# Seven block products in place of eight for adjacency times state, with a new order on ScalarE and VectorE

## The chip, the cores and the metric

The kernel runs on one core of a Trainium2 chip. The metric is the device time of one execution in microseconds; the median of three runs of the kernel before is 1438.47 us (1438.08 to 1440.51).

## What is computed

Eight graphs of 1024 nodes with 256 features go through two layers. The first is attention over the adjacency; the second is a gated recurrence of three steps. Each layer's result is added to its input and normalised.

```python
e = leaky_relu(s1[:, :, None] + s2[:, None, :]) * mask          # first layer
h_prime = softmax(e, axis=2) @ h
x = layernorm(x + elu(h_prime + beta * h))
...
for _ in range(3):                                              # second layer, from h = x
    a = einsum('nm,bmd->bnd', adj, h)                           # in_mat and out_mat are both adj
    z = sigmoid(lin([a, a], w3) + lin(h, u3)); r = sigmoid(lin([a, a], w4) + lin(h, u3))
    hv = tanh(lin([a, a], w5) + lin(r * h, u5))
    h = (1 - z) * h + z * hv
x = layernorm(x + h)
```

The adjacency is 0 or 1. To keep float32 accuracy, each factor of a product is split in a high part that TensorE's fp32r type holds and the low rest.

## The kernel before

`attention_part` does the first layer, eight graphs one after the other, in steps `it` of 128 rows. In the last graph (`following` is false) it also turns the adjacency and the gates' weights (`turn_operand` on TensorE, `operand_hi` L513 on ScalarE), and VectorE takes the maximum of the adjacency's low bits, tile by tile (`beyond_high` L715), reduces it and has TensorE turn it at step 7: `adj_rest` tells the engines whether the adjacency is exact in fp32r. If it is (it is for these inputs), the recurrence has two products, high and low state times the adjacency, in place of three.

`gated_part` does the recurrence. Two graphs at a time are a pair; a turn is one step of one of them, so a pair has six turns and the four pairs 24 (n = 0 to 23, n = 6 x pair + j). State s of a pair is stepped in turns j with j % 2 = s. Turns j = 0 and j = 5 are changing turns: a graph ends or begins there. Turns 1 to 4 are inner, and in the first three pairs each of them also carries two units: quarters of a later graph whose first layer's end (elu, residual, normalisation) is done beside the recurrence.

One turn on TensorE (`turn` L1174), in this order: `neighbours` (L1106), adjacency times state, 4 banks of 8 tiles, high and low, 64 matmuls of 512 columns; `update` (L1144), state times U3 and neighbours times W3, 48; `reset_gate` (L1157) and `candidate_neighbours` for the first half; `reset_gate` for the second half; `candidate_reset` (L1169, reset state times U5) for the first half; then both for the second half: 184 matmuls of 512 columns in all. Between them ScalarE takes the high parts out of PSUM (`neighbours_hi` L1233) and does the tanh of the gates (`update`, `reset_gate`, `candidate`), and VectorE the low parts (`neighbours_lo` L1342), the products with the reset gate (L1406) and the new state (`new_state` L1419, three steps for each quarter of it).

The new state has to be turned for the next product of the same graph, two turns later. VectorE turns blocks of 32 x 32 (`turn_state` L1400), and SP brings the blocks to their partitions with 16 transfers of 64 KB (`bring_back` L992); ScalarE and VectorE then split the rows into high and low part (`state_hi` L1239, `state_lo` L1388). In a changing turn the rows land elsewhere, and VectorE adds the residual and normalises (`add_residual` L1439, `result_norm` L1447, `result_scale` L1461); SP stores the result and loads the next graph's.

Each engine runs its list of instructions in order; semaphores hold it where it needs another's result. The order in `turn` of ScalarE (L1299) and VectorE (L1497) is written out by hand. SP's order is in its `turn` (L1034): rows, residual, `bring_back`, next state, saves of the units, store of the result, loads of the next turn's units.

## Time and profile before

| | |
|---|---|
| median of 3 runs | 1438.47 us |
| profiled execution | 1440.37 us |
| its span | 1438.6 us |
| TensorE (PE) busy | 97% |
| VectorE (DVE) busy | 73% |
| ScalarE (ACT) busy | 50% |
| mean granted clock of TensorE | 0.992 |

The recurrence's first matmul starts at 388.07 us, and its 24 turns take most of the span. Matmuls overlap, so a matmul's own duration (some 0.39 us) is longer than the step from one to the next; steps are read from stretches of many. A group's line number is that of the instruction, which can stand in a helper (L1136 is every gate product).

### The profile page before, as it was taken

The numbers are of one execution on the slowest core, as the hardware profiler recorded it, in microseconds if no ns is written. First come the engines' busy times: TensorE is split into PE (matmuls) and PEld (weight loads), VectorE is DVE, ScalarE is ACT, GpSimd is POOL, SyncE is SP. The second block draws the span as 40 slices with busy tenths as digits, with TensorE's granted clock in tenths as the row PEclk, the third lists the DMA queues.
The fourth block names the chain that finished last, engine by engine and source line by source line (L and its number), as shares of the span: only waits on it lengthen the run. The fifth ranks groups of instructions, "written<-read, shape, count | busy, mean of one in ns | idle before, by whom it ended". The sixth has DMA issues, their size and how long they took to land.

```text
span 1438.6 us, 19553 instructions
## 1 busy us (share of the span) xinstructions
PE 1400.6 (97%) x7255; PEld 1175.0 (82%) x7255; DVE 1044.4 (73%) x2084; ACT 717.9 (50%) x1127; POOL 46.6 (3%) x45
## 2 busy tenths in 40 slices
PE   7999999999899999999999999999999999999995
PEld 6999999998778777778777778777778777778774
DVE  5799989889547776667786667786666776544666
ACT  5988877787444443434443443343444333344322
POOL 0000000000000000000000000000000000000000
PEclk8999999999999999999999999999999999999998
DMA  6122111111323313343413233432224252001222
GB/s 219 31 89 89 59 45 60 60 45 60 115 61 89 81 44 81 98 129 82 130 41 79 74 103 80 126 102 75 75 72 118 59 147 59 19 12 30 59 55 63
DMA packets 110271, 111.94 MB, mean 78 GB/s; under 512 B 35936, under 2 KB 98144, under 8 KB 108256
## 3 DMA queue, kind: packets, MB, share of 16 engines
q1 hardware_dynamic: 109248, 109.88, 27.1%
q8 instruction: 60, 0.98, 0.3%
q10 hardware_dynamic: 928, 0.79, 0.2%
q14 instruction: 35, 0.29, 0.1%
HBM read 55.06 MB, written 31.46 MB: 60 GB/s over the span
## 4 chain that ended last, share of the span: by engine, by line
PE 86%; DVE 9%; issue 2%; ACT 2%; DMA 1%; POOL 0%; POOLq 0%; SPq 0%; DVEq 0%; ACTq 0%
PE upper L1136 28%; PE lower L1118 25%; PE lower L1136 18%; PE upper L392 7%; PE upper L349 3%; PE lower L359 2%; DVE logits L611 2%; DVE logits L605 1%; DVE pT_lo L599 1%; ACT logits L482 1%; PE lower L370 1%; DMA x_in<-in_x_dram 1%; ACT pT_hi L498 0%; DVE adjT_hi L588 0%; PE upper L330 0%
## 5 line engine op out<-in xcount | busy, mean ns | idle before, releaser
L1118 PE MATMUL lower<-adjT_hi,state_hi 128*128 128x512 f32 x768 | 302.7, 394 | 1.7 <-issue 1.7
L1118 PE MATMUL lower<-adjT_hi,state_lo 128*128 128x512 f32 x768 | 302.8, 394 | 0.0
L1411 DVE SCALAR_TENSOR_TENSOR reset<-reset,adj_rows 128x512 f32<-128x512 f32 x96 | 66.5, 693 | 168.6 <-ACT reset L1273 168.6
L1118 PEld LDWEIGHTS lower<-adjT_hi,state_hi 128*128 128x128 f32 x768 | 143.7, 187 | 37.4 <-issue 2.0
L1118 PEld LDWEIGHTS lower<-adjT_hi,state_lo 128*128 128x128 f32 x768 | 143.7, 187 | 35.5
L1237 ACT ACTIVATE aT_hi<-lower 128x512 fp32r<-128x512 f32 x96 | 57.2, 596 | 209.2 <-PE lower L1118 209.2
L1136 PE MATMUL upper<-aT_lo,gate_hi 128*128 128x512 f32 x384 | 151.8, 395 | 0.0
L1136 PE MATMUL upper<-aT_hi,gate_hi 128*128 128x512 f32 x384 | 151.7, 395 | 0.0
L1136 PE MATMUL upper<-aT_hi,gate_lo 128*128 128x512 f32 x384 | 151.7, 395 | 0.0
L1292 ACT ACTIVATE cand<-lower,bias 128x512 f32<-128x512 f32 x96 | 66.2, 689 | 138.1 <-DVE adj_rows L1430 103.9
L1263 ACT ACTIVATE adj_rows<-upper,bias 128x512 f32<-128x512 f32 x96 | 66.1, 688 | 133.1 <-PE upper L1136 130.3
L1346 DVE TENSOR_TENSOR aT_lo<-lower,aT_hi 128x512 fp32r<-128x512 f32 x96 | 64.0, 686 | 74.1 <-ACT aT_hi L1237 74.1
L1273 ACT ACTIVATE reset<-upper,bias 128x512 f32<-128x512 f32 x96 | 66.1, 688 | 102.1 <-PE upper L1136 102.1
L1416 DVE TENSOR_TENSOR reset_lo<-reset,reset_hi 128x512 fp32r<-128x512 f32 x96 | 64.1, 689 | 65.4 <-ACT reset_hi L1283 63.0
L392 PE MATMUL upper<-adjT_hi,pT_hi 128*128 128x256 f32 x512 | 94.8, 284 | 1.3 <-DVE pT_lo L599 1.0
L498 ACT ACTIVATE pT_hi<-lower 128x1024 fp32r<-128x1024 f32 x64 | 65.7, 1027 | 50.8 <-PE lower L359 50.6
L605 DVE SCALAR_TENSOR_TENSOR logits<-logits 128x1024 f32<-128x1024 f32 x64 | 77.6, 1213 | 18.1 <-ACT logits L482 18.1
L1136 PEld LDWEIGHTS upper<-aT_hi,gate_lo 128*128 128x128 f32 x384 | 71.9, 187 | 17.7
L1136 PEld LDWEIGHTS upper<-aT_hi,gate_hi 128*128 128x128 f32 x384 | 72.1, 188 | 17.5
L1136 PEld LDWEIGHTS upper<-aT_lo,gate_hi 128*128 128x128 f32 x384 | 72.0, 187 | 17.5
L392 PEld LDWEIGHTS upper<-adjT_hi,pT_hi 128*128 128x128 f32 x512 | 80.0, 188 | 4.4 <-DVE pT_lo L599 2.0
L611 DVE CUSTOM_DVE_ANT_0 logits<-logits,adj_rows 128x1024 f32<-128x1024 f32 x64 | 77.9, 1218 | 0.4
...
## 6 DMA issues: line engine op xcount, KB each, us to landing
state_rows<-late_rows SPq DMA_DIRECT2D x256, 64.0 KB, 2.0
...
```

The source lines that it names most:

```text
L392: last = nc.tensor.matmul(mix_bank[it % 2][:, 0:FEAT], w, m, start=(n == 0), stop=(n == len(prods) - 1), skip_group_check=True)
L498: nc.scalar.activation(pT_hi[it % 2][:, :, :], pT_bank[it % 2], ACT.Copy).then_inc(pT_hi_ready, 1)
L605: nc.vector.scalar_tensor_tensor(out=s, in0=s, scalar=SLOPE, in1=s, op0=ALU.mult, op1=ALU.max).then_inc(leaky, 1)
L611: nc.vector.tensor_tensor_reduce(logits[it % 2][:, :], logits[it % 2][:, :], adj_rows[:, it, :], 1.0, LOWEST, ALU.mult, ALU.max, row_max[: ...
L1118: last = nc.tensor.matmul(lower[q][:, :], w, m, start=(i == 0), stop=(i == len(prods) - 1))
L1136: last = nc.tensor.matmul(bank_, w, m, start=(start and i == 0), stop=(stop and i == len(prods) - 1), skip_group_check=True)
L1263: nc.scalar.activation(z_tanh[:, o, half(c)], upper[q][:, :], ACT.Tanh, bias=bias[:, 0, o:o + 1], scale=0.5).then_inc(z_ready, 1)
L1273: nc.scalar.activation(reset[:, o, :], upper[q][:, :], ACT.Tanh, bias=bias[:, 1, o:o + 1], scale=0.5).then_inc(r_ready, 1)
L1292: nc.scalar.activation(cand[:, o, :], lower[q][:, :], ACT.Tanh, bias=bias[:, 2, o:o + 1]).then_inc(cand_ready, 1)
L1346: nc.vector.tensor_tensor(aT_lo[:, f, half(c)], lower[q][:, :], f32(aT_hi[:, f, half(c)]), ALU.subtract).then_inc(aT_lo_ready, 1)
L1411: nc.vector.scalar_tensor_tensor(out=reset[:, o, :], in0=reset[:, o, :], scalar=1.0, in1=hT[s][:, o, half(c)], op0=ALU.add, op1=ALU.mult). ...
L1416: nc.vector.tensor_tensor(reset_lo[:, o, :], reset[:, o, :], f32(reset_hi[:, o, :]), ALU.subtract).then_inc(reset_lo_ready, 1)
```

## The change

From turn 1 on the adjacency product is done by blocks. The state (features by nodes) is cut in 2 x 2 blocks A11 to A22 and the turned adjacency in B11 to B22; with S1 = A21 + A22, S2 = S1 - A11, S3 = A21 - A11, S4 = A12 - S2 and T1 = B12 - B11, T2 = B22 - T1, T3 = B12 - B22, T4 = B21 - T2 seven block products give the four blocks of the result, by way of the sums U2, U3, C22, C21 and C12. Turn 0 stays as it was. Each product is 4 tiles, high and low: 8 matmuls of 512 columns.

- TensorE: `seven_products` in place of `neighbours`, with one quarter of U3 (`own_part`) ahead of the last product; U3's other quarters come ahead of all of W3.
- VectorE: the five sums (`add_first`, `add_third`, `add_product`) from PSUM, the four combinations of the state (`combine`), the low parts of seven blocks in place of four (`parts_lo`); the four T are made once, ahead of turn 0 (`mix_adjacency`, into the space of the adjacency's low part). The scaling of units and results moves to ScalarE (`unit_scale`, `result_scale`); VectorE makes its bias (`unit_shift`, `result_shift`).
- ScalarE: keeps the first product (`keep_first`), high parts of the sums and of seven blocks (`rows_hi`, `combined_hi`), the scalings.
- The order in a turn on ScalarE and VectorE is new, with one for j = 1, one for j = 2 to 4 and one for changing turns. The second half of the state is turned in the next turn, behind the sums, and both halves use one buffer (`turn_state` waits for the other half's transfers). In changing turns `bring_back` waits for "S1 T1", since S1 and S2 lie where the rows land.
- The test of the adjacency is for 0 or 1: VectorE makes (a - 1) a in one of two buffers (`bit_product`), ScalarE sums its absolute value (`bit_sum`), tile by tile.

A second network, `all_products`, does the same for an adjacency that is not 0 or 1; it isn't run here. The gates' products are unchanged. The core of the diff, blank lines left out:

```diff
+    def bits_at(it):
+        return [t for t in range(NT) if it == (t * 3) // 4]
...
+        def bit_sum(t):
+            act.wait_ge(bits_ready, t + 1)
+            nc.scalar.activation(bit_products[t % 2], bit_products[t % 2], ACT.Abs,
+                                 accum_out=rest_bits[:, t:t + 1]).then_inc(bits_summed, 1)
...
+                    for t in bits_at(it - 1):
+                        bit_sum(t)
...
-        def beyond_high(t):
-            nc.vector.tensor_reduce(rest_bits[:, t:t + 1], adj_rows[:, t, :].bitcast(mybir.dt.uint16)[:, 0::2],
-                                    mybir.AxisListType.X, ALU.max).then_inc(bits_ready, 1)
+        def bit_product(t):
+            if t < 2:
+                for g in range(2):
+                    dve.wait_ge(stored[g], 32)
+                    dve.wait_ge(x1_turned_ready, 4)
+            else:
+                dve.wait_ge(bits_summed, t - 1)
+            nc.vector.scalar_tensor_tensor(out=bit_products[t % 2], in0=adj_rows[:, t, :], scalar=1.0, in1=adj_rows[:, t, :],
+                                           op0=ALU.subtract, op1=ALU.mult).then_inc(bits_ready, 1)
...
+                dve.wait_ge(bits_summed, NT)
...
+    SEVEN = ("A11 B11", "S2 T2", "S1 T1", "A12 B21", "S3 T3", "A22 T4", "S4 B22")
+    SUMS = ("U2", "U3", "C22", "C21", "C12")
+    PLAIN, COMBINED = ("A22", "A11", "A12"), ("S1", "S3", "S2", "S4")
+    STATE_PARTS = PLAIN + ("S3", "S4", "S1", "S2")
...
+                sp.wait_ge(product_done, product(n, "S1 T1"))
...
+            def seven_products(n):
+                def multiply(which, bank, fresh_bank):
+                    l, r = which.split()
+                    for m in range(GROUP):
+                        for part, v in ((h_hi, 0), (h_lo, 1)):
+                            last = nc.tensor.matmul(lower[bank][:, :], left(part, v, l)[:, m, :], right(r)[:, m, :],
+                                                    start=(fresh_bank and m == 0 and part is h_hi),
+                                                    stop=(m == GROUP - 1 and part is h_lo), skip_group_check=True)
+                    last.then_inc(product_done, 1)
+                pe.wait_ge(h_lo_ready, part_ready_at(n - 1, "A11"))
+                pe.wait_ge(cand_ready, 4 * n - 4 + 1)
+                multiply("A11 B11", 0, True)
+                pe.wait_ge(cand_ready, 4 * n - 4 + 2)
+                pe.wait_ge(mixes_ready, 4)
+                pe.wait_ge(h_lo_ready, part_ready_at(n - 1, "S2"))
+                multiply("S2 T2", 1, True)
+                pe.wait_ge(cand_ready, 4 * n - 4 + 3)
+                multiply("S1 T1", 2, True)
+                pe.wait_ge(first_kept, n)
+                multiply("A12 B21", 0, False)
+                pe.wait_ge(sum_ready, summed(n, "U2"))
+                multiply("S3 T3", 1, False)
+                pe.wait_ge(cand_ready, 4 * n - 4 + 4)
+                multiply("A22 T4", 3, True)
+                own_part(n, 0)
+                pe.wait_ge(h_lo_ready, part_ready_at(n - 1, "S4"))
+                pe.wait_ge(sum_ready, summed(n, "C22"))
+                multiply("S4 B22", 2, False)
...
+            def own_part(n, q):
+                c, o = divmod(q, KC)
+                if isinstance(n, int) and n == 0:
+                    pe.wait_ge(shared.mixed_ready, NT * BATCHES)
+                else:
+                    pe.wait_ge(r_ready, 4 * n - 4 + q + 1)
+                pe.wait_ge(hT_lo_ready, 4 * n + 2 * c + 2)
+                gate(upper[q][:, :], weights(U3, o, hT_hi, hT_lo, half(c)), True, False)
+            def update(n, begun):
+                for q in range(begun, 4):
+                    own_part(n, q)
+                for c in range(HALVES):
+                    pe.wait_ge(aT_lo_ready, 4 * n + 3 + c)
+                    for o in range(KC):
+                        gate(upper[2 * c + o][:, :], weights(W3, o, aT_hi, aT_lo, half(c)), False, True).then_inc(z_done, 1)
...
+                    seven_products(n)
+                    update(n, 1)
...
+        def keep_first(n):
+            act.wait_ge(product_done, product(n, "A11 B11"))
+            nc.scalar.activation(first_product, lower[0][:, :], ACT.Copy).then_inc(first_kept, 1)
+        def first_hi(n):
+            act.wait_ge(product_done, product(n, "A12 B21"))
+            nc.scalar.activation(aT_hi[:, 0, half(0)], lower[0][:, :], ACT.Copy).then_inc(aT_hi_ready, 1)
+        def sum_high(n, which):
+            act.wait_ge(sum_ready, summed(n, which))
+            f, c = int(which[1]) - 1, int(which[2]) - 1
+            nc.scalar.activation(aT_hi[:, f, half(c)], partial[which], ACT.Copy).then_inc(aT_hi_ready, 1)
...
+        def result_scale(b, tiles):
+            act.wait_ge(y_shift, b + 1)
+            for t in tiles:
+                last = nc.scalar.activation(result[:, t, :], result[:, t, :], ACT.Identity, bias=shift[:, t:t + 1], scale=rstd[:, t:t + 1])
+            if t == NT - 1:
+                last.then_inc(y_normal, 1)
...
+            if n == 0:
+                neighbours_hi(n, 0)
                 act.wait_ge(hT_loaded[0], 128)
                 for c in range(HALVES):
                     next_state_hi(n, 0, c)
-            for b, q in units:
-                elu_exp(b, q)
-            neighbours_hi(n, 1)
-            if inner:
-                state_hi(n)
-            elif not last:
-                rows_hi(n, coming)
+                neighbours_hi(n, 1)
+            else:
+                if j > 1:
+                    part(elu_exp, 0)
+                first_hi(n)
+                sum_high(n, "C22")
+                if j > 1:
+                    part(elu_exp, 1)
+                sum_high(n, "C21")
+                sum_high(n, "C12")
+                if j == 1:
+                    part(elu_exp, 0)
+            if not last:
+                rows_hi(n, inner, coming)
+            if j > 1:
+                part(unit_scale, 0)
+            else:
+                part(elu_exp, 1)
             update(n, 0)
+            if not last:
+                combined_hi(n, inner, ("S3", "S4"), b)
             if inner:
                 act.wait_ge(hT_ready, 4 * n)
-            elif not last:
-                act.wait_ge(hT_loaded[s], 128 * (pair + 1 if j == 0 else pair + 2))
-            if not last:
                 next_state_hi(n, s, 0)
             update(n, 1)
+            if inner:
+                combined_hi(n, inner, ("S1", "S2"), b)
             reset_gate(n, 0)
+            if not (inner or last):
+                combined_hi(n, inner, ("S1", "S2"), b)
             reset_parts(n, 0)
-            reset_gate(n, 1)
-            candidate(n, 0)
-            reset_parts(n, 1)
+            if inner:
+                next_state_hi(n, s, 1)
+                if j == 1:
+                    part(unit_scale, 0)
+                part(unit_scale, 1)
+                reset_gate(n, 1)
+                candidate(n, 0)
+                reset_parts(n, 1)
+            else:
+                if not last:
+                    act.wait_ge(hT_loaded[s], 128 * (pair + 1 if j == 0 else pair + 2))
+                    next_state_hi(n, s, 0)
+                if b is not None:
+                    result_scale(b, range(GROUP))
+                reset_gate(n, 1)
+                reset_parts(n, 1)
+                candidate(n, 0)
+                if not last:
+                    next_state_hi(n, s, 1)
+                if b is not None:
+                    result_scale(b, range(GROUP, NT))
             candidate(n, 1)
             if not last:
-                next_state_hi(n, s, 1)
+                keep_first(n + 1)
...
+        def add_first(n):
+            dve.wait_ge(first_kept, n)
+            dve.wait_ge(product_done, product(n, "S2 T2"))
+            nc.vector.tensor_tensor(partial["U2"], lower[1][:, :], first_product, ALU.add).then_inc(sum_ready, 1)
+        def add_third(n):
+            dve.wait_ge(product_done, product(n, "S3 T3"))
+            nc.vector.tensor_tensor(partial["U3"], lower[1][:, :], first_product, ALU.add).then_inc(sum_ready, 1)
...
+        def combine(n, inner):
+            for which, a_, b_, op in (("S1", "A21", "A22", ALU.add), ("S3", "A21", "A11", ALU.subtract),
+                                      ("S2", "S1", "A11", ALU.subtract), ("S4", "A12", "S2", ALU.subtract)):
+                if which in ("S2", "S4"):
+                    dve.wait_ge(combined, len(COMBINED) * n + COMBINED.index(which))
+                nc.vector.tensor_tensor(fresh(which, inner), fresh(a_, inner), fresh(b_, inner), op).then_inc(combined, 1)
...
+            nc.vector.tensor_tensor(T[0], B["B12"], B["B11"], ALU.subtract).then_inc(mixes_ready, 1)
+            nc.vector.tensor_tensor(T[2], B["B12"], B["B22"], ALU.subtract).then_inc(mixes_ready, 1)
+            dve.wait_ge(mixes_ready, 1)
+            nc.vector.tensor_tensor(T[1], B["B22"], f32(T[0]), ALU.subtract).then_inc(mixes_ready, 1)
+            dve.wait_ge(mixes_ready, 3)
+            nc.vector.tensor_tensor(T[3], B["B21"], f32(T[1]), ALU.subtract).then_inc(mixes_ready, 1)
...
+            if n or c:
+                dve.wait_ge(back_loaded, 256 * n + 128 * c)
...
             if first:
+                neighbours_lo(n, 0)
                 for c in range(HALVES):
                     for o in range(KC):
                         dve.wait_ge(hT_hi_ready, 2 * c + o + 1)
                         nc.vector.tensor_tensor(hT_lo[:, o, half(c)], hT[0][:, o, half(c)], f32(hT_hi[:, o, half(c)]),
                                                 ALU.subtract).then_inc(hT_lo_ready, 1)
-            part(join_parts, 0)
-            part(unit_stats, 0)
+                neighbours_lo(n, 1)
+            else:
+                if j > 1:
+                    part(join_parts, 0)
+                add_third(n)
+                add_product(n, "C22", 2, "U3", "S1 T1")
+                if b is None:
+                    turn_state(n - 1, other, 1)
+                first_lo(n)
+                add_product(n, "C21", 3, "U3", "A22 T4")
+                sum_low(n, "C22")
+                if b is not None:
+                    turn_state(n - 1, other, 1)
+                add_product(n, "C12", 2, "U2", "S4 B22")
+                if j > 1:
+                    part(unit_stats, 0)
+                sum_low(n, "C21")
+                sum_low(n, "C12")
+            if j == 1:
+                part(join_parts, 0)
+                part(unit_stats, 0)
             part(join_parts, 1)
-            neighbours_lo(n, 1)
-            part(unit_scale, 0)
             part(unit_stats, 1)
+            part(unit_shift, 0)
+            if not last:
+                parts_lo(n, inner, PLAIN)
+                combine(n, inner)
             if inner:
-                state_lo(n)
-            elif not last:
-                rows_lo(n)
-            part(unit_turn, 0)
-            part(unit_scale, 1)
-            part(unit_turn, 1)
-            if b is not None:
-                add_residual(n, b)
-                result_norm(b)
-            if not last:
+                part(unit_shift, 1)
+                if j > 1:
+                    part(unit_turn, 0)
+                parts_lo(n, inner, ("S3", "S4"))
                 next_state_lo(n, other, 0)
-            reset_gate(n, s, 0)
-            if b is not None:
-                result_scale(b)
+                parts_lo(n, inner, ("S1", "S2"))
+                reset_gate(n, s, 0)
+                next_state_lo(n, other, 1)
+                if j == 1:
+                    part(unit_turn, 0)
+                part(unit_turn, 1)
+            else:
+                if b is not None:
+                    add_residual(n, b)
+                    result_norm(b)
+                reset_gate(n, s, 0)
+                if b is not None:
+                    result_shift(b)
+                    dve.wait_ge(y_ready, 4 * b + 4)
+                if not last:
+                    parts_lo(n, inner, ("S3", "S4"))
+                    parts_lo(n, inner, ("S1", "S2"))
             reset_gate(n, s, 1)
             new_state(n, s, 0)
             if not last:
-                if first:
-                    for g in range(2):
-                        dve.wait_ge(x1_stored[g], 32)
-                else:
-                    dve.wait_ge(back_loaded, 256 * n)
                 turn_state(n, s, 0)
             new_state(n, s, 1)
             if not last:
-                turn_state(n, s, 1)
-                next_state_lo(n, other, 1)
+                add_first(n + 1)
+                if not inner:
+                    for c in range(HALVES):
+                        next_state_lo(n, other, c)
+        mix_adjacency()
```

## Rows read from the trace of the kernel before

**Rows 1.** Page, part 1: busy us (share of the span) xinstructions.

```profile
PE 1400.6 (97%) x7255; PEld 1175.0 (82%) x7255; DVE 1044.4 (73%) x2084; ACT 717.9 (50%) x1127; POOL 46.6 (3%) x45
```

**Rows 2.** Chain that ended last, in order of time: start us, us, what.

```profile
560.40 14.94 PE lower L1118 x64
575.33 14.00 PE upper L1136 x60
...
603.42 14.94 PE lower L1118 x64
```

**Rows 3.** Stretches: us, busy (count) per engine, granted clock, DMA share, GB/s.

```profile
560.20:603.20 43.00, 43.00 (x185) 34.38 (x184) 30.55 (x57) 18.04 (x30) 2.15 (x2) 1.00 0.34 98
```

**Rows 4.** Timeline, VectorE: start us, us, engine, line, operation, count [idle, releaser].

```profile
566.20 0.69 DVE L1430 SCALAR_TENSOR_TENSOR adj_rows<-cand,adj_rows 128x512 f32<-128x512 f32 x1
...
576.00 0.69 DVE L1346 TENSOR_TENSOR aT_lo<-lower,aT_hi 128x512 fp32r<-128x512 f32 x1 [0.80 <-ACT aT_hi L1237]
...
578.46 2.49 DVE L1391 TENSOR_TENSOR state_lo<-state_rows,state_hi 128x512 fp32r<-128x512 f32 x4
...
600.22 0.69 DVE L1425 TENSOR_TENSOR cand<-cand,adj_rows 128x512 f32<-128x512 f32 x1
600.94 0.69 DVE L1427 SCALAR_TENSOR_TENSOR cand<-adj_rows,cand 128x512 f32<-128x512 f32 x1
```

**Rows 5.** Timeline, ScalarE, the same turn.

```profile
575.37 0.60 ACT L1237 ACTIVATE aT_hi<-lower 128x512 fp32r<-128x512 f32 x1 [2.95 <-PE lower L1118]
575.86 2.18 ACT L1244 ACTIVATE state_hi<-state_rows 128x512 fp32r<-128x512 f32 x4
...
597.77 0.69 ACT L1292 ACTIVATE cand<-lower,bias 128x512 f32<-128x512 f32 x1 [0.71 <-PE lower L1136]
```

**Rows 6.** Timeline, SyncE's DMA issues, an inner and a changing turn.

```profile
562.89 10.43 SPq L1000 DMA_DIRECT2D state_rows<-late_rows  x16
...
680.83 0.40 SPq L1026 DMA_DIRECT2D out_dram<-x_rows  x1
685.28 0.34 SPq L972 DMA_DIRECT2D x_rows<-mixed_rows  x1
...
686.65 0.43 SPq L973 DMA_DIRECT2D x_rows<-in_x_dram  x1
```

**Rows 7.** One line, L1000, from 560 to 580 us: issue to landing.

```profile
DMA to landing us min/median/max: 2.0/2.0/2.1
```

**Rows 8.** Timeline, VectorE, around the start of the recurrence.

```profile
368.56 1.21 DVE L717 TENSOR_REDUCE rest_bits<-adj_rows 128x1 f32<-128x1024 uint16 x1
...
371.80 0.34 DVE L623 SCALAR_TENSOR_TENSOR probs<-beta_ident,row_sum,probs 128x128 f32<-128x128 f32 x1
...
392.74 0.69 DVE L1346 TENSOR_TENSOR aT_lo<-lower,aT_hi 128x512 fp32r<-128x512 f32 x1 [7.23 <-ACT aT_hi L1237]
```

**Rows 9.** Groups by line, ScalarE, 339 to 389 us.

```profile
L490 ACT ACTIVATE probs<-logits,neg_max 128x1024 f32<-128x1024 f32 x5 | 5.7, 1145 | 0.0
...
L490 ACT ACTIVATION_READ_ACCUMULATOR probs<-logits,neg_max 128x1 f32 x5 | 1.0, 192 | 0.0
```

**Rows 10.** Timeline, ScalarE, around the start of the recurrence.

```profile
370.56 0.60 ACT L517 ACTIVATE gate_hi<-upper 128x512 fp32r<-128x512 f32 x1 [0.26 <-PE upper L415]
...
381.28 0.60 ACT L521 ACTIVATE adjT_hi<-upper 128x512 fp32r<-128x512 f32 x1 [0.26 <-PE upper L421]
```

**Rows 11.** Timeline, TensorE, at the beginning and before the recurrence.

```profile
24.29 0.55 PE L349 MATMUL upper<-W_hi,adjT_hi 128*128 128x258 f32 x1 [2.79 <-DVE adjT_hi L592]
...
381.17 0.27 PE L430 MATMUL upper<-identity,rest_bits 128*1 128x128 f32 x1
...
388.07 0.49 PE L1118 MATMUL lower<-adjT_hi,state_hi 128*128 128x512 f32 x1 [1.75 <-issue]
```

**Rows 12.** Stretches at the beginning, columns as in rows 3.

```profile
24.20:26.00 1.80, 1.72 (x8) 1.75 (x9) 1.80 (x4) 1.14 (x4) 0.00 (x0) 0.50 1.02 393
...
28.00:30.00 2.00, 2.00 (x10) 1.81 (x9) 0.85 (x1) 1.55 (x3) 0.00 (x0) 0.50 0.63 80
```

233 lines of the change are left out of this document (162 added, 71 removed).

## The prediction

> **What bounds the kernel now.** I read the busy times first. TensorE is busy for 97% of the span [rows 1], and that alone says little, since pipelined matmuls count as busy. The chain of waits in order of time says more. From the first recurrent turn on it is TensorE with no gap: 64 adjacency matmuls in 14.94 us, then gate products, then again 64 adjacency matmuls [rows 2]. From one 64 to the next lie 43.02 us, for inner turns and for changing ones alike, 24 times. So each matmul of 512 columns advances the chain by 14.94/64 = 0.2334 us, and a turn is 184 of these (42.9 us). In such a turn VectorE is busy 30.6 us and ScalarE 18.0 us [rows 3]: no bound today, but VectorE has only 12.5 us left.
>
> I use these steps. VectorE starts independent 128x512 steps 0.60 us apart (four in 2.49 us, the last one 0.69 long) and dependent ones 0.72 apart; a result of ScalarE is read by VectorE 0.63 us after it started [rows 4, 5]. ScalarE's copies follow each other every 0.5 us (four in 2.18 us) [rows 5].
>
> **What TensorE saves.** Turns 1 to 23 do seven products of 8 matmuls instead of 64: 8 x 0.2334 = 1.87 us a turn, 23 x 1.87 = 42.9 us. Turn 0 stays. A turn would last 176 x 0.2334 = 41.08 us. I count time t from the first matmul of a turn: "S2 T2" ends at 3.7, "S1 T1" at 5.6, "A12 B21" at 7.5, "S3 T3" at 9.3, "A22 T4" at 11.2, "S4 B22" (behind one part of U3) at 14.5; the adjacency's low half is wanted at 18.7, the first reset operand (U5) at 32.7, the second at 38.3.
>
> **What VectorE and ScalarE gain.** Per turn VectorE gets five sums out of PSUM, four combinations S1 to S4 and three more low parts: 12 x 0.6 = 7.3 us. It loses four scalings of 256 columns in unit turns (1.3 us). That makes about 36.6 us of work in 41.1. The sums are shown by no row; nearest are the low parts read from PSUM and from SBUF, 0.69 us long both [rows 4], so I take 0.6 a step, at most 0.69. ScalarE gets about 3 us a turn on 18.0: no bound. Its scalings of 256 columns lie between 0 and the 0.5 of a copy of 512; I take 0.3.
>
> Is the order kept? I laid out one turn from the steps. *Inner turns 2 to 4 of a pair with units (nine).* VectorE starts the last step of the old state 5.8 us into the turn (566.20 - 560.40) [rows 2, 4], U2 0.6 later, ready by 7.1 to 7.3, and "S3 T3" wants it at 7.5. Then join 0, U3 (9.5), C22, the turning of the state's second half (10.9 to 12.1), and the sums. The eight transfers of that half are issued 0.65 us apart (16 in 10.43) and land 2.0 us later [rows 6, 7]: t = 18.8 to 19.4, 4 to 5 us later than now. Here VectorE is itself busy with units until 20.4, so this costs nothing. Low parts, combinations, S parts and reset follow; the first reset operand is done at 32.3 (wanted 32.7). The second hangs, as now, on ScalarE's candidate (597.77), whose place in the turn's end is unchanged; the update that follows starts at 600.22, as TensorE comes to that operand [rows 4, 5]. It is done 0.1 to 0.2 us ahead. So the cover is 0.1 to 0.4 us. I take 0.1 us a turn: 0.9 us; without it, each late microsecond is paid in full. The four turns of the last pair have no units: nothing.
>
> *Turn 1 of a pair with units (three).* Here ScalarE has its second exponential (elu) behind the three plain copies that wait for the landed state, and VectorE's join 1 stands ahead of the low parts. So the chain is serial: landing 18.8, copies to 20.4, exponential, join 1 at 21.0, its statistics to 23.7, plain low parts to 25.7, combinations to 28.3. Queued on ScalarE behind S4's copy (28.4) are the next state's copies and the update's second half: 30.7, where TensorE wanted it at 29.9 (0.8 late). Then S1 and S2's copies, reset tanh 32.2 to 33.4, products, copies, low parts: 35.7, against 33.5 (2.2 late), and again 0.3 at the second operand. 3.3 us for turn 1 of the first pair.
>
> In the next two pairs SP adds to this. The result's scaling moves from VectorE, where its store is issued at 680.83, 34.4 us into a turn that began at 603.42 + 43.02 [rows 2, 6], to ScalarE behind the first candidate: 40.1. Behind the store SP waits for it before it issues the four unit loads: 4.45 us from store to first load, 1.8 more for the four [rows 6]. They end at t = 5.3 of the next turn, and bring_back's transfers are queued behind them (they could start at about 2). The first half then lands at 12.2 and not before 10.9: 1.3 us more, 4.6 us each. Together 3.3 + 4.6 + 4.6 = 12.5 us.
>
> *Changing turns (eight, the first and the last among them).* bring_back now waits for "S1 T1" (5.6). Its halves land at 13 and about 21.5 to 22; residual and statistics take VectorE to 28, the first reset operand is done at 30.9 (wanted 32.7), the second at 37.6 (wanted 38.3). Nothing. The state's last update starts earlier at the end of the last turn: -0.6 us.
>
> **The head of the recurrence.** Four mixes of the adjacency (2048 wide, so about 9 us on VectorE by the 1.2 of 1024 columns [rows 8]) lie ahead of turn 0's low parts. VectorE idles 7.2 us there now [rows 8], and TensorE wants the low half only 20 us in: nothing. The test for 0/1 is different. VectorE's product is as wide as the maximum it replaces (1.2 us), but each must wait for a sum on ScalarE, about 1.2 us (nearest: an exponential with accumulation, 1.15 and 0.19 [rows 9]; at least 0.9), queued behind that step's operand copies. The product of tile 6 (now at 368.56) has to wait for the sum of tile 4, behind the gate's copy that starts at 370.56 and lasts 0.6: 372.3 at best. With the product (1.1) and the gate's low part (0.6) add_self (371.80) moves to about 374.1, and with it TensorE's turning, 2.3 us [rows 8, 10]. The sum of tile 7 stands behind the copies that end at 381.9, so the maximum that TensorE turns at 381.17 is ready at 383.2, plus 2.3: 385.5. That delays the last mix and the network by 4.3 us [rows 10, 11]. Bounds: 1 (only the first wait shows) to 5.5.
>
> **Sum.** -42.9 + 4.3 + 12.5 + 0.9 - 0.6 = -25.8 us. The profiled execution took 1440.37 us (span 1438.6 and 1.8 around it): 1414.6. The median of the runs shown, 1438.47, is 0.13% lower; from it 1412.7, say 1413.
>
> **Rivals.**
> *All hidden.* If turn 1's waits and the tail's fall within covers that I undercount, 40 of the 43 us are kept: 1398 to 1403. For it: nothing of the tail lay on the chain by more than a few microseconds; against it: the serial order in the code.
>
> *VectorE becomes the bound (slower).* If steps start only after the one before has ended, 0.69 instead of 0.60 apart, the 33 steps and eight short ones between U2 and the first reset operand of a unit turn take 3.4 us more, less 0.4 of cover: 3 us in each of 12 unit turns, 36 us, 1449. It eats the cover from a step of 0.62 on, and makes the kernel slower than before from 0.68 (25.8/12 + 0.4 us over 33 steps). The Trainium skill, VectorE: DVE Perf Modes, "The DRAIN you can't avoid", states that the next operation does not start until the pipe is empty; the trace differs, four steps of 0.69 in 2.49 us [rows 4].
>
> *The clock falls.* After a gap of 2.79 us TensorE came back at a granted 0.50 (1.2 GHz), and stayed there for some 6 us [rows 11, 12], which costs 3 us. My gap of 2.2 to 3.5 us in turn 1 is near: three times 3 us, 1422. The Trainium skill, TensorE: Matmul & The Clock Gate, "HAM oscillation — how this bites in real kernels", says that waits between bursts of matmuls throttle the array again; the trace agrees [rows 11, 12].
>
> *Covers missed everywhere.* U2 is ready 0.1 to 0.2 us ahead of "S3 T3". If extra waits cost 0.6 us in each of 23 turns, the sum is 1427.
>
> **Chances.** Forecast 0.55, all hidden 0.13, clock 0.12, covers missed 0.13, VectorE bound 0.07. The range takes the first four: 1400 to 1428. Below 1435.6 (0.2%, about what can be told from no change) lies all but the last and a worse form of missed covers: faster 0.91, same 0.03, slower 0.06.
>
> **What would show it.** Right: matmuls from turn to turn 41.1 us apart in most turns, some 44 to 46 in turns 1, 7 and 13, where TensorE waits for VectorE's reset low part; the first adjacency matmul some 4 us later than 388.07; bring_back's second half issued near t = 12; unit turns with VectorE above 36 us. Wrong: VectorE steps more than 0.62 apart, a granted clock below 1 behind turn 0, or waits of TensorE for sum_ready in every turn.

## The result, and the profile after

The changed kernel took 1417.35 us (median of four runs, 1415.78 to 1418.32) beside 1438.41 us for the kernel before: a ratio of 0.9843, 95% interval 0.9831 to 0.9856. It is faster, inside the range of 1400 to 1428, and 4.4 us above the forecast. The profiled execution took 1415.78 us (span 1414.0), the fastest of the four.

Part 1 of its page answers [rows 1]: VectorE is busy 147 us longer, ScalarE 99, TensorE 41 less.

```profile
PE 1359.7 (96%) x7071; PEld 1142.8 (81%) x7071; DVE 1191.3 (84%) x2291; ACT 816.7 (58%) x1339; POOL 46.1 (3%) x45
```

The chain of waits answers [rows 2]; each line kept here starts a turn (0, 1, 2, 3, 6, 8, 9, 12, 14 and the last, 23).

```profile
390.70 15.19 PE lower L1194 x64
...
433.89 9.32 PE lower L1206 x40
478.91 11.14 PE lower L1206 x48
...
520.01 11.14 PE lower L1206 x48
...
643.20 11.14 PE lower L1206 x48
...
732.95 11.14 PE lower L1206 x48
...
774.05 11.14 PE lower L1206 x48
...
897.33 11.14 PE lower L1206 x48
...
985.87 11.13 PE lower L1206 x48
...
1355.56 11.14 PE lower L1206 x48
```

Most turns now last 41.0 to 41.2 us in place of 43.02. Three do not: turn 1 has 45.0; from 643.20 to 732.95 lie turns 6 and 7, 41.0 and 48.75; from 897.33 to 985.87 turns 12 and 13, 41.0 and 47.5. Turns 1, 7 and 13 are the second turns of the three pairs with units, "turn 1" of the forecast. What they look like, by stretches (columns as in [rows 3]): turn 1, a usual inner turn, turn 7.

```profile
433.90:478.90 45.00, 41.75 (x177) 32.76 (x177) 39.07 (x70) 21.68 (x38) 1.83 (x2) 1.00 0.25 64
478.90:520.00 41.10, 41.10 (x178) 32.94 (x177) 36.61 (x67) 21.69 (x38) 2.21 (x2) 1.00 0.32 84
...
684.20:732.90 48.70, 43.57 (x177) 33.86 (x177) 39.06 (x70) 21.94 (x39) 1.83 (x2) 0.96 0.38 101
```

TensorE's waits in turn 7 and then in turn 1 (total, times, longest):

```profile
PE upper L1273 <- ACT adj_rows L1448: 4.2, 2, 3.2
PE lower L1273 <- DVE reset_lo L1682: 1.0, 2, 0.6
...
PE lower L1273 <- DVE reset_lo L1682: 2.5, 2, 1.9
PE upper L1273 <- ACT adj_rows L1448: 0.7, 1, 0.7
```

In both, TensorE waits for the update gate's second half on ScalarE and for VectorE's reset low part, the two places that the forecast named. VectorE's timeline shows what stands ahead of them, and what happens at the head:

```profile
337.24 1.28 DVE L706 TENSOR_TENSOR x_in<-x_in 128x512 f32<-128x512 f32 x2
...
371.19 1.22 DVE L736 SCALAR_TENSOR_TENSOR late_rows<-adj_rows 128x1024 f32<-128x1024 f32 x1 [3.58 <-ACT late_rows L532]
...
383.10 0.16 DVE L749 TENSOR_REDUCE rest_bits<-rest_bits 128x1 f32<-128x8 f32 x1 [3.06 <-ACT late_rows L532]
...
440.38 2.49 DVE L1702 TENSOR_TENSOR hT_lo<-adj_rows,hT_hi 128x512 fp32r<-128x512 f32 x4
...
454.79 0.69 DVE L1578 SCALAR_TENSOR_TENSOR x_rows<-elu,x_rows 128x512 f32<-128x512 f32 x1 [1.71 <-ACT elu L1426]
...
697.66 1.30 DVE L1670 STREAM_TRANSPOSE late_rows<-adj_rows 128x512 f32<-128x512 f32 x2 [2.63 <-DMA state_rows<-late_rows]
...
708.83 0.69 DVE L1578 SCALAR_TENSOR_TENSOR x_rows<-elu,x_rows 128x512 f32<-128x512 f32 x1 [3.43 <-ACT elu L1426]
```

VectorE's halves of a weight matrix (337.24 above) serve as a mark ahead of the head. The same line of the kernel before:

```profile
339.52 1.28 DVE L693 TENSOR_TENSOR x_in<-x_in 128x512 f32<-128x512 f32 x2
```

ScalarE's plain copies, which wait for the landed state, in turns 1, 7 and 13:

```profile
452.49 1.67 ACT L1412 ACTIVATE state_hi<-state_rows 128x512 fp32r<-128x512 f32 x3 [2.29 <-DMA state_rows<-late_rows]
...
706.53 1.67 ACT L1412 ACTIVATE state_hi<-state_rows 128x512 fp32r<-128x512 f32 x3 [4.01 <-DMA state_rows<-late_rows]
...
959.47 1.67 ACT L1412 ACTIVATE state_hi<-state_rows 128x512 fp32r<-128x512 f32 x3 [3.01 <-DMA state_rows<-late_rows]
```

At the head VectorE's product of tile 6 waits 3.58 us for ScalarE's sum, and the last maximum 3.06. From the mark (337.24 here, 339.52 before) to the network's first matmul lie 53.46 us (390.70 - 337.24); it was 48.55 (388.07 - 339.52). The head costs 4.9 us; 2.3 of them do not show in the total, since this execution's start-up happened to be that much shorter (in the runs below with the same head this mark lies between 336.9 and 340.2). Four independent steps still take 2.49 us: VectorE's step has stayed at 0.60. In turn 1 the second join idles 1.71 us behind ScalarE's exponential, in turn 7 3.43, and there the state's second half waits 2.63 us for a landing. The copies start 18.60 us into turn 1, 22.33 into turn 7 and 21.14 into turn 13: 3.7 and 2.5 us later, and by just that these two turns are longer than turn 1.

### The profile page after: what moved, and what is told of

The parts are those of the page before. It is cut to its first block, busy times and chain, and to the rows that moved or that the text cites. A ratio compares the mean times of both kernels' runs of the same rounds, so it can differ in the third digit from the quotient of the medians.

```text
span 1414.0 us, 19810 instructions
## 1 busy us (share of the span) xinstructions
PE 1359.7 (96%) x7071; PEld 1142.8 (81%) x7071; DVE 1191.3 (84%) x2291; ACT 816.7 (58%) x1339; POOL 46.1 (3%) x45
## 4 chain that ended last, share of the span: by engine, by line
PE 76%; DVE 11%; ACT 6%; issue 3%; DMA 2%; SPq 2%; POOL 0%; POOLq 0%; DVEq 0%; ACTq 0%
PE upper L1273 25%; PE lower L1206 19%; PE lower L1273 16%; PE upper L397 7%; PE upper L354 3%; PE lower L364 3%; SPq L1077 2%; DVE logits L624 1%; DVE logits L618 1%; DVE pT_lo L612 1%; PE lower L1194 1%; ACT logits L487 1%; DMA state_rows<-late_rows 1%; ACT pT_hi L503 1%; PE lower L375 1%
## 5 line engine op out<-in xcount | busy, mean ns | idle before, releaser
L1399 ACT ACTIVATE aT_hi<-neighbour_sums 128x512 fp32r<-128x512 f32 x69 | 43.6, 632 | 135.3 <-DVE neighbour_sums L1624 135.3
L503 ACT ACTIVATE pT_hi<-lower 128x1024 fp32r<-128x1024 f32 x64 | 65.7, 1027 | 46.9 <-PE lower L364 46.6
L1206 PE MATMUL lower<-adjT_lo,sums_over_adj 128*128 128x512 f32 x368 | 89.5, 397 | 0.0
L1206 PEld LDWEIGHTS lower<-adjT_lo,sums_over_adj 128*128 128x128 f32 x368 | 69.4, 189 | 16.5
L1273 PE MATMUL lower<-reset_hi,gate_hi 128*128 128x512 f32 x192 | 77.9, 406 | 4.6 <-DVE reset_lo L1682 4.6
L1448 ACT ACTIVATE adj_rows<-upper,bias 128x512 f32<-128x512 f32 x96 | 62.1, 677 | 34.3 <-PE upper L1273 34.2
L1394 ACT ACTIVATE aT_hi<-lower 128x512 fp32r<-128x512 f32 x23 | 13.8, 599 | 110.3 <-PE lower L1206 110.3
L397 PE MATMUL upper<-h_hi,pT_hi 128*128 128x256 f32 x256 | 74.6, 291 | 1.5 <-DVE pT_lo L612 1.5
L1273 PE MATMUL upper<-hT_hi,gate_hi 128*128 128x512 f32 x192 | 76.0, 396 | 0.0
L1273 PE MATMUL upper<-hT_hi,gate_lo 128*128 128x512 f32 x192 | 75.9, 395 | 0.0
```

The costliest lines, as they stand in the source:

```text
L397: last = nc.tensor.matmul(mix_bank[it % 2][:, 0:FEAT], w, m, start=(n == 0), stop=(n == len(prods) - 1), skip_group_check=True)
L503: nc.scalar.activation(pT_hi[it % 2][:, :, :], pT_bank[it % 2], ACT.Copy).then_inc(pT_hi_ready, 1)
L1206: last = nc.tensor.matmul(lower[bank][:, :], left(part, v, l)[:, m, :], right(r)[:, m, :], start=(fresh_bank and m == 0 and part is h_hi), ...
L1273: last = nc.tensor.matmul(bank_, w, m, start=(start and i == 0), stop=(stop and i == len(prods) - 1), skip_group_check=True)
L1399: nc.scalar.activation(aT_hi[:, f, half(c)], partial[which], ACT.Copy).then_inc(aT_hi_ready, 1)
L1448: nc.scalar.activation(z_tanh[:, o, half(c)], upper[q][:, :], ACT.Tanh, bias=bias[:, 0, o:o + 1], scale=0.5).then_inc(z_ready, 1)
```

## The experiments

Each kernel is the changed one with the edit shown. The kernel before ran beside them at 1440.0 to 1440.3 us (1438.4 beside the changed kernel), so ratios are compared; the lengths of turns come from the chain of each trace.

| run | us, median | ratio to before (95%) | turns 1, 7, 13 (us) |
|---|---|---|---|
| changed kernel | 1417.35 | 0.9843 (0.9831 to 0.9856) | 45.0, 48.8, 47.5 |
| old test | 1414.13 | 0.9820 (0.9806 to 0.9833) | 45.1, 48.0, 47.5 |
| loads between | 1414.61 | 0.9830 (0.9816 to 0.9843) | 45.9, 47.3, 46.1 |
| exponential early | 1409.79 | 0.9792 (0.9779 to 0.9805) | 43.2, 44.9, 44.9 |
| filled wait | 1419.03 | 0.9853 (0.9838 to 0.9868) | 45.9, 49.2, 48.3 |
| units first | 1405.13 | 0.9763 (0.9750 to 0.9777) | 41.1, 44.0, 42.6 |
| sums first | 1413.29 | 0.9819 (0.9805 to 0.9832) | 45.0, 48.4, 48.7 |
| units and sums first | 1399.24 | 0.9716 (0.9703 to 0.9730) | 41.1, 44.1, 42.6 |
| loads by ScalarE | 1415.34 | 0.9834 (0.9820 to 0.9847) | 45.9, 47.4, 47.1 |
| all three | 1398.12 | 0.9720 (0.9706 to 0.9733) | 41.1, 43.6, 43.1 |

**The head: the old test back.**

```diff
-            nc.vector.scalar_tensor_tensor(out=bit_products[t % 2], in0=adj_rows[:, t, :], scalar=1.0, in1=adj_rows[:, t, :],
-                                           op0=ALU.subtract, op1=ALU.mult).then_inc(bits_ready, 1)
+            nc.vector.tensor_reduce(rest_bits[:, t:t + 1], adj_rows[:, t, :].bitcast(mybir.dt.uint16)[:, 0::2],
+                                    mybir.AxisListType.X, ALU.max).then_inc(bits_ready, 1)
...
-                    for t in bits_at(it - 1):
-                        bit_sum(t)
```

> The changed kernel, with only the test of the adjacency put back: VectorE's maximum over the low 16 bits of each adjacency tile, nothing on ScalarE (it tells whether the low parts are zero, no longer whether the entries are 0 or 1). My theory: the test is all of the head's cost, since VectorE's products and the last maximum wait for ScalarE's sums. In the profiled runs the network's first matmul moved from 388.07 to 390.70 us although the attention part was 2.2 us ahead from its start-up on, so the cost is about 4.8 us, of which about 1.4 us is TensorE's last mix at a granted 0.65. Expected: first matmul of the network at 386 us if the start-up is as in the changed kernel's profile, no idle of VectorE on ScalarE's sums, a granted 1.00 in the last mix, and 1417.4 - 4.8 = 1412.6 us (1411 to 1414). Rival, the four mixes of the adjacency (9 us of VectorE) are what delays the start: unchanged, 1417 us, first matmul at 390 us or later.

Measured 1414.13, 0.9820. VectorE's halves and the network's first matmul in its timeline and chain:

```profile
339.20 1.28 DVE L704 TENSOR_TENSOR x_in<-x_in 128x512 f32<-128x512 f32 x2
```
```profile
387.71 15.19 PE lower L1186 x64
```

48.51 us lie between them, as before the change (48.55), with the four mixes of the adjacency still there. So the test is all of the head's 4.9 us, and the mixes cost nothing. By the ratios the gain is 2.3 thousandths, 3.3 us, with an uncertainty of 1.8 thousandths (2.6 us); the median lies just above the expected 1411 to 1414.

**The head: the same test, its sums earlier in ScalarE's queue.**

```diff
+                if not following:
+                    for t in bits_at(it - 1):
+                        bit_sum(t)
                 ahead(b, u, it, 2, following, high_probs)
...
-                    for t in bits_at(it - 1):
-                        bit_sum(t)
```

> The changed kernel, with only ScalarE's sums of the 0/1 test moved: ahead of the copies of the turned probabilities in a step, not behind the operand copies (the test stays as it is). ScalarE idles 1.5 to 2.3 us at that place. My theory: the place of the sums in ScalarE's queue, not the work, is the cost; VectorE's product of tile 6 no longer waits (3.58 us in the changed kernel), the sum of tile 7 is done at about 379.4 us, the last maximum at 380.3, and the network starts near 387.7, as with the old test: 2.5 to 3.5 us off, 1414 to 1415. Rival, the added work itself (8 products more of 1.2 us than the maxima they replace, 8 sums of 1.1 us) delays the stage wherever it stands: 0 to 1 us, 1416.5 to 1417.5.

Measured 1413.29, 0.9819. Its mark stands at 337.30; the last maximum no longer waits, and the network starts 48.70 us behind the mark:

```profile
377.75 0.15 DVE L750 TENSOR_REDUCE rest_bits<-rest_bits 128x1 f32<-128x8 f32 x1
```
```profile
386.00 15.19 PE lower L1195 x64
```

The products and sums themselves cost 0.15 us (48.70 against 48.55). The sums' place in the queue cost 4.8. The rival falls.

**Turn 1: the exponential early.**

```diff
                 if j == 1:
                     part(elu_exp, 0)
+                    part(elu_exp, 1)
             if not last:
                 rows_hi(n, inner, coming)
             if j > 1:
                 part(unit_scale, 0)
-            else:
-                part(elu_exp, 1)
```

> The changed kernel, with only one move: in turn 1 of a pair ScalarE's second exponential stands ahead of the three plain copies that wait for the landed state, not behind them. My theory: VectorE's second join then no longer waits for the landing (it idled 1.7 us there in turn 1 and 3.4 us in turn 7), so low parts and combinations start that much earlier. Turn 1 shortens by 1.7 us, turns 7 and 13 by 3.3 us each and by up to 1.7 us more of clock: 8 to 11.5 us, 1406 to 1409. Rival, VectorE's units are simply too much work ahead of the low parts wherever the exponential stands: 0 to 2 us, 1415.5 to 1417.5.

Measured 1409.79, 0.9792, just above the expected 1406 to 1409. Turn 1 is 1.8 us shorter, turns 7 and 13 3.8 and 2.6: 8.2 in all, and the granted clock stays at 1.00 in all three. The serial link landing, copies, exponential, join was real, and it was nearly half of the 18.0 us that these turns lose.

**Turn 1: the units among the sums, as in the other inner turns.**

```diff
-                if j > 1:
+                if j >= 1:
                     part(elu_exp, 0)
...
-                if j == 1:
-                    part(elu_exp, 0)
```
(and so for every unit part of ScalarE's and VectorE's turn)

> The changed kernel, with the late units undone: turn 1 of a pair takes the order of the other inner turns (both exponentials among the sums on ScalarE, the first join ahead of U3 on VectorE, scalings and turnings as there). My theory: the unit loads have landed by then even in turns 7 and 13 (the first two are issued 4.3 and 4.7 us into the turn, U3 is added at 9.3), so nothing of the sums is held up, and the units are off the serial chain behind the landed state. Turn 1 falls from 45.0 to 41.1 to 41.5 us; turns 7 and 13 keep bring_back's late landing (22.3 us) and fall to about 44, 1 us below the 44.9 of the run with the early exponential: 3.7 + 4.7 + 3.6 = 12 us, 1405 us (1403 to 1408). Rival, the loads come too late: ScalarE waits for them ahead of A12's copy and VectorE ahead of U3, TensorE waits for sums; turn 1 gains 3.9 us, turns 7 and 13 lose 1 to 3 us each: 1415 to 1420.

Measured 1405.13, 0.9763, the expected number. The chain has turn 1 at 41.1 us:

```profile
436.85 11.14 PE lower L1206 x48
477.91 11.11 PE lower L1206 x48
```

Turns 7 and 13 fall to 44.0 and 42.6. One detail went otherwise: ScalarE's first exponential in turn 7 did wait for the loads, until 9.1 us into the turn, yet TensorE waited only 0.6 us for sums in the whole recurrence. "Late units behind the sums", a part of the change, costs this kernel some 12 us (12.2 by the medians, 11.5 by the ratios).

**SP's queue and the DMA engines in turns 7 and 13.** Three edits: the loads behind the first half of bring_back; the loads issued by ScalarE; and stores and loads of an eighth of the bytes.

```diff
                 if j % 2 == 0:
+                    if j:
+                        between()
                     sp.wait_ge(state_turned, 4 * n - 4 + j + 2)
...
+                        for b_, q in units_of(pair, 1):
+                            load_unit(b_, q)
```

> The changed kernel, with only the four unit loads ahead of turns 7 and 13 issued by SP behind the first eight transfers of bring_back, not ahead of them. My theory: SP's wait for the result's store and the four loads hold bring_back back; without them its second half is issued at about 12 us into the turn and landed at 19.8, not 22.3. Turns 7 and 13 shorten by 2.5 us each, and by up to 1.7 more if the granted clock no longer falls behind TensorE's 3.2 us wait: from 48.7 and 47.5 us to about 45 (turn 1 of the first pair has 45.0). 1410.5 to 1412.5 us. Rival, the length of these turns comes from ScalarE's late second exponential alone and the landing is covered: under 1 us, 1416.5 to 1417.5.

Measured 1414.61, 0.9830; turns 7 and 13 fall by 1.5 and 1.4 us, less than the 2.5 expected, and the median is neither in the expected 1410.5 to 1412.5 nor in the rival's range. The landing did come earlier: the copies start 20.05 us into turn 7 in place of 22.33. But now the clock falls behind TensorE's wait for the reset part (1.95 us), which takes back 0.8 (see the clock below).

```diff
             if not last:
                 keep_first(n + 1)
+            if j == 0 and pair and units_of(pair, 1):
+                act.wait_ge(stored, 16 * (b + 1))
+                for b_, q in units_of(pair, 1):
+                    load_unit(act, b_, q)
```
(and SP no longer issues these four)

> The changed kernel, with only one queue changed: the four unit loads ahead of turns 7 and 13 (and their wait for the result's store) are issued by ScalarE, which idles from 2.5 to 7.5 us of those turns, not by SP ahead of bring_back. My theory: SP's queue is the only thing that makes turns 7 and 13 longer than turn 1 of the first pair. bring_back then starts at about 2 us and its second half lands at 19.2 us as in turn 1; both turns fall to 45.0 us (45.9 if the granted clock falls behind the 2 us wait): 3.7 + 2.5 = 6 us off, 1411 (1410 to 1413). Rival, the store and the loads hold bring_back's landing on the DMA engines themselves, whoever issues them: turns 7 and 13 stay over 47, 1415 to 1417.

Measured 1415.34, 0.9834, and this theory fell: turns 7 and 13 are only 1.4 and 0.4 us shorter and stay over 47. bring_back was issued from 2.0 us into turn 7 on, but VectorE still waited for its first half, which landed more than 5 us behind the last of its eight issues (0.65 us apart from 689.04 on, so until 694.2):

```profile
699.36 1.30 DVE L1672 STREAM_TRANSPOSE late_rows<-adj_rows 128x512 f32<-128x512 f32 x2 [1.48 <-DMA state_rows<-late_rows]
```

So the transfers wait on the DMA engines, not only on SP. From issue to landing (turn 1, then turn 7 of the changed kernel; size, median us):

```profile
state_rows<-late_rows SPq DMA_DIRECT2D x16, 64.0 KB, 2.0
...
out_dram<-x_rows SPq DMA_DIRECT2D x1, 1024.0 KB, 4.5
state_rows<-late_rows SPq DMA_DIRECT2D x16, 64.0 KB, 2.7
```

The store moves 1 MB and the four loads another. In the changed kernel's turn 7 the DMA share (the column before the last) is full while the store runs, and again while the loads and bring_back do:

```profile
686.00:688.00 2.00, 2.00 (x10) 1.60 (x9) 1.93 (x4) 0.60 (x1) 0.00 (x0) 1.00 1.03 346
692.00:694.00 2.00, 2.00 (x10) 1.65 (x9) 1.65 (x3) 0.30 (x1) 0.00 (x0) 1.00 1.06 329
```

The Trainium skill, DMA: Bandwidth & Descriptors, "Issuing engines are not separate DMA queues", says that transfers from every issuing engine end up on the same 16 DMA engines and interleave there; this run agrees.

```diff
-            sp.dma_start(out_tiles[b], result[:, :, :]).then_inc(stored, 16)
+            few = b in (1, 3)
+            sp.dma_start(out_tiles[b][:SUB // 2] if few else out_tiles[b], result[:SUB // 2, :, :] if few else result[:, :, :]).then_inc(stored, 16)
```
(the eight loads likewise, once on ScalarE's queue and once on SP's; seven eighths of two results are then not written, and the units of turns 7 and 13 work on old rows)

> The run with ScalarE's unit loads again, but the two stores of a result ahead of turns 7 and 13 and the eight unit loads there carry 16 of 128 partitions (an eighth of the output of two batches is written, and the units of those two turns work on old rows in the other partitions; nothing else is left out, the instructions are the same). There turns 7 and 13 kept 47.4 and 47.1 us although bring_back was issued from 2.0 us on. Theory now: the store's and the loads' 2 MB keep the DMA engines full (busy share 1.03 to 1.07) while bring_back's packets queue behind them, landing 5 us behind the last issue in place of 2.0. With an eighth of the bytes the state's second half is turned at 10.9 us, its landing is at 19.2, and turns 7 and 13 have 45.0 us (45.9 if the clock falls). Rival, something else that only a turn behind a changing turn has (the residual, the late store's place) holds them: still over 47.

> The changed kernel with the same two stores and eight loads cut to 16 of 128 partitions, all on SP's queue as it was. Theory, bytes: the store then lands in some 2 us in place of 4.5 and SP comes to bring_back at about 4 us in place of 6.1, with the DMA engines free: first half landed at about 11.2, turns 7 and 13 at 45.0 to 46 us. Rival, the order on SP's queue is what counts whatever the bytes: 47.5 to 48.7 us as now.

These two ran once each, at 1414.18 and 1415.07 us. With few bytes the landing is back at 2.0 us (here on ScalarE's queue), and the state's second half is turned at 10.8 us into turn 7 (695.48, the turn began at 684.73), as expected:

```profile
state_rows<-late_rows SPq DMA_DIRECT2D x16, 64.0 KB, 2.0
out_dram<-x_rows SPq DMA_DIRECT2D x1, 128.0 KB, 2.6
```

Turns 7 and 13 then last 46.9 and 46.8 us, and 46.8 and 46.3 with everything on SP's queue, where 45.0 to 46 was expected; turn 1 of the same two runs lasts 45.85. With few bytes the queue's order makes a difference of 0.5 us at most. What the bytes are worth shows where ScalarE's plain copies start: 22.33 us into turn 7 of the changed kernel, 20.96 with the loads on ScalarE's queue, 19.64 and 19.61 with few bytes on either queue. That is 1.3 us on ScalarE's queue and 2.7 on SP's. The turns gain 0.8 less, 0.5 and 1.9, as here too the clock now falls behind the wait for the reset part.

Turn 1 has 18.60, so 1.0 us is left that neither the queue nor these bytes explain. It lies in the landing of the state's second half: with few bytes on ScalarE's queue its last transfer, issued at 701.3 us, landed 3.0 us later, where those ahead of the last two took 2.0 to 2.1. Why stays open.

**The clock.**

```diff
                 candidate_neighbours(0)
+                if not with_rest and j == 1 and 0 < pair < PAIRS - 1:
+                    for i in range(12):
+                        nc.tensor.matmul(lower[2][:, :], gates_hi[W5][:, 0, chunk(0)], aT_hi[:, 0, half(0)], start=True, stop=True, skip_group_check=True)
                 reset_gate(n, 1)
```

> The changed kernel, with twelve matmuls of 512 columns more in turns 7 and 13, into a bank that is free and whose result nobody reads, just ahead of TensorE's wait for the second half of the update gate (3.2 us there in turn 7; the twelve take 2.8 us). It measures the clock by itself. If the fall of the granted clock to 0.71 to 0.85 behind that wait follows from the wait: the clock stays at 1.00 through turns 7 and 13, and they shorten by 1.0 to 1.7 us each, 1414 to 1415.5 us. Rival, the clock falls anyway, or the time is set by ScalarE and VectorE there and not by TensorE's speed: no gain, 1417.4, or a loss of up to 2.8 us each where the wait was shorter, up to 1423.

Measured 1419.03, 0.9853: no gain. TensorE's timeline in turn 7:

```profile
717.11 2.96 PE L1335 MATMUL lower<-aT_hi,gate_hi 128*128 128x512 f32 x12
720.50 0.50 PE L1273 MATMUL upper<-aT_hi,gate_hi 128*128 128x512 f32 x1 [0.43 <-ACT adj_rows L1451]
...
725.51 0.50 PE L1273 MATMUL lower<-reset_hi,gate_hi 128*128 128x512 f32 x1 [1.96 <-DVE reset_lo L1685]
...
727.46 0.63 PE L1273 MATMUL lower<-reset_lo,gate_hi 128*128 128x512 f32 x1
```

The filled wait no longer brings the clock down (matmuls 0.23 us apart before and behind it), but TensorE, done earlier, now waits 1.96 us for VectorE's reset part (0.39 there in the changed kernel), and the clock falls behind that wait (0.43 us apart from 727 on, the level of 1.2 GHz). In turn 7 of the changed kernel itself the slow clock costs nothing that can be seen: behind the slow matmuls TensorE still waits for VectorE, 0.39 and 0.56 us, and the turn is longer than turn 1 by the late landing alone. Where TensorE is the bound behind the wait, it costs. Nine of the kernels have the same turn 1 with the same waits (0.7 us, then 1.95 to 1.96 for the reset part), and differ there in the clock alone. The changed kernel, then the run with the loads between:

```profile
465.00:470.00 5.00, 3.05 (x14) 2.16 (x13) 4.42 (x8) 4.71 (x9) 0.00 (x0) 1.00 0.00 0
470.00:475.00 5.00, 5.00 (x23) 3.92 (x21) 3.67 (x6) 4.98 (x10) 0.00 (x0) 1.00 0.64 175
```
```profile
465.00:470.00 5.00, 3.05 (x13) 2.14 (x12) 4.50 (x8) 4.71 (x9) 0.00 (x0) 0.94 0.00 0
470.00:475.00 5.00, 5.00 (x18) 3.92 (x17) 3.10 (x5) 4.29 (x9) 0.00 (x0) 0.72 0.63 174
```

Their turns last 45.0 and 45.9 us: 0.8 for the fall, not 3. Of the nine, three have 45.0 to 45.1 at a granted 1.00 and six 45.8 to 45.9 at 0.96. Part of a fall's price is hidden in turn 1, since the wait for the second reset part (0.6 us at 1.00) is then gone.

**VectorE's cover.**

```diff
                 parts_lo(n, inner, ("S1", "S2"))
+                for i in range({2: 1, 3: 2, 4: 3, 8: 4, 9: 6, 10: 8, 14: 1, 15: 2, 16: 3}.get(n, 0)):
+                    nc.vector.tensor_reduce(cand[:, 0, i:i + 1], hT[s][:, 0, half(0)], mybir.AxisListType.X, ALU.max)
                 reset_gate(n, s, 0)
```

> The changed kernel, with steps of VectorE that nobody needs (a maximum over 512 columns into one column, about 0.6 us each) ahead of the first reset product in the nine inner unit turns 2 to 4 of a pair: 1, 2 and 3 in turns 2, 3, 4; 4, 6 and 8 in turns 8, 9, 10; 1, 2 and 3 again in turns 14, 15, 16. It measures VectorE's cover. By my forecast's layout the first reset operand is done 0.1 to 0.4 us ahead, so a turn grows by k x 0.6 less 0.1 to 0.4: 41.4, 42.0, 42.6 in turns 2 to 4 and 43.2, 44.4, 45.6 in turns 8 to 10; the run takes about 1433 us. Rival, the cover is larger than I laid out (over 1.2 us): turns with one and two steps stay at 41.1, and each of the others is as much shorter.

Measured 1437.41, one run, where about 1433 was expected. Stretches of turns 2, 3 and 4, then 9 and 10:

```profile
481.70:523.20 41.50, 41.41 (x178) 32.92 (x177) 37.24 (x68) 21.68 (x38) 2.21 (x2) 1.00 0.31 77
523.20:565.20 42.00, 41.33 (x177) 32.83 (x176) 37.77 (x69) 21.68 (x38) 2.21 (x2) 1.00 0.30 76
565.20:607.80 42.60, 41.33 (x177) 32.84 (x177) 38.35 (x70) 21.80 (x38) 2.21 (x2) 1.00 0.31 86
...
782.20:826.60 44.40, 41.35 (x178) 32.88 (x177) 40.15 (x73) 21.80 (x38) 2.21 (x2) 1.00 0.27 69
826.60:874.10 47.50, 42.93 (x178) 34.05 (x177) 41.49 (x75) 21.79 (x38) 1.77 (x2) 0.96 0.31 91
```

From chain to chain the turns last 41.44, 42.03 and 42.63 us with one, two and three steps: 0.34, 0.93 and 1.53 above 41.10, so the cover is 0.26 to 0.27 us (0.60 - 0.34, 1.20 - 0.93, 1.80 - 1.53). The same numbers of steps in turns 14, 15 and 16 give 41.44, 42.24 and 42.63; the 0.2 us more with two steps stays unexplained. Six steps give 44.4, as expected; four and eight give 44.8 and 47.5, 1.6 and 1.9 more, and in these two the clock fell (0.96). VectorE, with 4.5 us of idle time in turn 2 of the changed kernel (36.61 busy of 41.10), is on the chain from half a step on.

**Both moves, and all three.**

> The two moves of the runs with the units first and with the sums first together; everything is computed as in the changed kernel. My theory: they lie in different stages and add up: 12 and 3 us off, 1402 us (1400 to 1405). Rival, one of them does not hold: 1405 or 1414.

> The three moves together: the units of turn 1 in the order of the other inner turns, the sums of the 0/1 test first, and the unit loads ahead of turns 7 and 13 issued by ScalarE. Everything is computed as in the changed kernel. My theory: with bring_back landed at 19.2 us and the units among the sums, turns 7 and 13 have 41.1 to 41.5 us like every other inner turn; against the run with the first two moves (44.1 and 42.6) 4 us off: 1395 (1394 to 1397). Rival, the loads are landed later than by SP and hold ScalarE's first exponential ahead of A12's copy: nothing gained, 1399.

Measured 1399.24 (0.9716) and 1398.12 (0.9720). The two moves add up: by the ratios 1.3 per cent below the changed kernel, 2.8 below the kernel before (1400 to 1405 was expected). ScalarE's loads add nothing, as the rival had it, and the expected 1395 did not come: turns 7 and 13 together last 86.7 us in both. That the DMA engines are full either way is the likely reason, shown above for the loads alone and not in this pair. The two ratios do not differ beyond their intervals.

## Why the prediction was right, and where it missed

By steps, for the profiled execution (forecast 1414.6, measured 1415.78):

- **The products.** Turns without loss last 41.0 to 41.2 us (forecast 41.08). Against the 43.02 us of a turn before that is 1.94 us each and not 1.87, since I took a turn as 184 x 0.2334 = 42.95: 1.6 us better over the turns.
- **The head, +4.3.** Right in both places. On the time axis of the kernel before, whose start-up was 2.28 us longer, the product of tile 6 came at 373.5 (forecast 372.3 at best) and TensorE turned the maximum at 385.6 (383.32 + 2.28, forecast 385.5); the sum measured 4.9. I had priced TensorE's last mix as it was. Behind TensorE's wait of 1.92 us for the maximum it ran at a granted 0.62 (between the levels of 1.2 and 2.4 GHz) and took 4.43 us in place of 2.96; 0.86 of that went where TensorE had a wait behind the mix in the kernel before.
- **Turn 1 of the first pair, +3.3.** Measured 3.9. The waits stood where I put them: idle times of 0.7 us for the update gate, 1.95 for the first reset part, 0.6 for the second. Each delays TensorE by some 0.25 more than it idles (the matmul ahead is 0.39 long where the step is 0.23, and the first one behind takes 0.34 to the next), so about 1.0, 2.2 and 0.8 stand beside the forecast 0.8, 2.2 and 0.3.
- **Turns 7 and 13, +4.6 each.** The term that was mis-sized: 7.7 and 6.4, so 3.7 and 2.5 more than turn 1 and not 1.3. My step was that bring_back only queues behind SP's loads, with transfers landing 2.0 us after issue as in [rows 7]. Those rows are of a stretch in which nothing else moves. In turns 7 and 13 the store and the loads fill the DMA engines, and in turn 7 the first half's transfers land 2.5 to 4.2 us after issue; putting the loads on another queue did not bring 2.0 back, cutting their bytes did. The state's second half is turned 2.7 and 2.5 us later than in turn 1 (697.66 and 951.60, 13.5 and 13.3 us into the turns, against 10.7), where I had 1.3. In turn 7 its last transfers land 3.1 us after issue, 1.0 more, for which no run shows the cause. A part of this comes from ScalarE: its scalings of 256 columns follow each other every 0.49 us (four in 2.08 ahead of this store), not 0.3, so the store comes 0.7 us later than I laid out (684.04, 40.8 us into turn 6, and not 40.1).
- **Inner unit turns, +0.1 each.** Measured 0.0; the cover, stated as 0.1 to 0.4, is 0.27. **Changing turns** 0: 41.0 us, right. **End** -0.6: from the last turn's start to the end of the span 58.4 us in place of 60.9, 1.9 of it the products, so -0.5 to -0.6.
- **Start-up**, no step of mine: -2.3 in this execution.

Together: -25.8 - 1.6 + 0.6 + 0.6 + 4.9 - 0.9 - 2.3 = -24.5, and the measured difference is 24.6. So the total came close partly by luck: a start-up that was 2.3 us short and turns that were 2.5 better than laid out (1.6 and 0.9) hide most of the 6.1 by which the head, turn 1 and turns 7 and 13 were dearer, and the median lies 4.4 us above 1413.

**The rivals.** *VectorE the bound* fell: independent steps are still 0.60 apart. *The clock falls* came true in turns 7 and 13, and in turn 1 of some executions, and with it one sign that I had named for being wrong, a granted clock below 1 behind turn 0. Its price was not the 3 us a turn that I gave it: nothing that can be seen in turns 7 and 13 of the changed kernel, 0.8 us in turn 1 where it fell there, 1.6 and 1.9 in two turns with spare steps. The Trainium skill, TensorE: Matmul & The Clock Gate, "HAM oscillation — how this bites in real kernels", says that waits between bursts of matmuls throttle the array again; the trace agrees where the clock fell, and shows waits of 1.95 and 3.05 us behind which it did not. *All hidden* (1398 to 1403) is what the kernel gives when two queues are ordered otherwise: 1399. *Covers missed everywhere* did not come.
